# A CIN recommender tower: the mask column moved into G, layer 2 in blocks, and part of a contraction split in three fp32r products

### What is the reference?

```python
e  = jnp.stack([tbl_f[ids[:, f]] for f in range(64)], axis=1)      # [512, 64, 16]
def _cin_layer(x0, xi, W):                                          # W: [64*Fi, 128]
    return jnp.einsum('bid,bjd,ijn->bnd', x0, xi, W.reshape(64, Fi, 128))
h, outs = e, []
for W in (W0, W1, W2):                                              # Fi = 64, 128, 128
    h = _cin_layer(e, h, W); outs.append(h)
sums = jnp.concatenate(outs, axis=1).sum(axis=-1)                   # [512, 384]
...
# sums with dense_ctx (16 columns): 400 -> 512 -> 256 -> 1 (relu, relu), all float32
```

### Which lines change?

- The mask's column is a 65th "field" of the block-diagonal operand: `half_mask` for the high part, zeros for the low one. `g_product` gives 65 fields of G (260 columns, not 256), the 65th of which is h1's sum; the separate mask product (float32, 128x8) and two copies by ScalarE are gone.
- The first half of layer 2 runs as 32 fields behind slot 123 and 32 behind the last quad, where it was 11 fields behind each of slots 122 to 126 and 9 behind 127.
- In group 4, the contractions of the eight odd tiles 1 to 15 are three fp32r products of halves; ScalarE makes the high half of z, VectorE the low one, two steps later, and both halves of W0's tiles are made once (slots 41 and 44).
- Two quads each of tiles 2, 3 and 4 go from D to V.
- The last of three additions W0a + W0b (5 tiles) moves behind group 0, to slot 6; group 0 contracts those five tiles with both parts.
- Group 2's row selection, its steps and one low half of W1 are moved by a slot or two, the last `g_product` between quads by one (11 to 12).

```diff
-    "FDPDPVPDPDPDPDPD",      (tiles 2, 3, 4)
+    "FDPDPVPDPVPDPVPD",
-LOW_AT = [1, 3, 14, 18, 20, 7, 9, 11]
+LOW_AT = [1, 3, 16, 18, 20, 7, 9, 11]
-BASE_AT = [None, 2, 11]
-W0_SUM_AT = 8
+BASE_AT = [None, 2, 10]
+W0_SUM_SLOT = 6
-HEAD = [None, 4, -1, 5, 0]
+HEAD = [None, 4, -2, 5, 0]
-G_SLOT = [15] * (TILES - 1) + [11]
+G_SLOT = [15] * (TILES - 1) + [12]
-L2_FROM = 122
-L2_STEP = 11
+L2_AT = 123
+SPLIT = list(range(1, NT0 - 1, 2))
+SPLIT_GROUP = NG - 1
+ZHBUFS = 4
+LO_LAG = 2
+W0_HI_SLOT, W0_LO_SLOT = 41, 44
...
# GpSimd, once: the 65th field of both buffers
+            for out, op in ((bd_hi, ALU.mult), (bd_lo, ALU.subtract)):
+                both = half_mask[:].unsqueeze(1).to_broadcast([P, 2, TS // 2])
+                nc.gpsimd.tensor_tensor(out[:, :, :, F], both, both, op).then_inc(bd_ready, 1)
...
# ScalarE
+            def z_high(n):
+                e, g, zi = SPLIT.index(n), SPLIT_GROUP, SPLIT_GROUP * NT0 + n
+                wait_product(act, g, n)
+                if e >= ZHBUFS:
+                    act.wait_ge(z_used, zi - (n - SPLIT[e - ZHBUFS]) + 1)
+                copy(z_hi[:, e % ZHBUFS, 0:WIDTH[g]], z[:, zi % ZBUFS, 0:WIDTH[g]], z_hi_ready)
...
+                if s == W0_HI_SLOT:
+                    for part in range(len(W0_PARTS)):
+                        act.wait_ge(w0_sum[part], 1)
+                    copy(w0_hi[:], w0[:, 1:NT0 - 1:2, :], w0_hi_ready)
+                for n in SPLIT:
+                    if s == STEP_SLOT[SPLIT_GROUP][n]:
+                        z_high(n)
...
-                    copy(h1sum[:, 0:S - TS], small[:, 0:S - TS], h1sum_part)
...
-            copy(h1sum[:, S - TS:], sum_last, h2sum_ready)
...
# VectorE
+            def z_low(n):
+                e, g, zi = SPLIT.index(n), SPLIT_GROUP, SPLIT_GROUP * NT0 + n
+                dve.wait_ge(z_hi_ready, e + 1)
+                if e >= ZHBUFS:
+                    dve.wait_ge(z_used, zi - (n - SPLIT[e - ZHBUFS]) + 1)
+                buf, cols = e % ZHBUFS, slice(0, WIDTH[g])
+                nc.vector.tensor_tensor(z_lo[:, buf, cols], z[:, zi % ZBUFS, cols], z_hi[:, buf, cols].bitcast(F32),
+                                        ALU.subtract).then_inc(z_lo_ready, 1)
...
-                if n == W0_SUM_AT:
-                    w0_add(2)
...
+                if s == W0_SUM_SLOT:
+                    dve.wait_ge(z_used, NT0)
+                    w0_add(2)
...
+                if s == W0_LO_SLOT:
+                    dve.wait_ge(w0_hi_ready, 1)
+                    nc.vector.tensor_tensor(w0_lo[:], w0[:, 1:NT0 - 1:2, :], w0_hi[:].bitcast(F32), ALU.subtract).then_inc(w0_lo_ready, 1)
...
+                for n in SPLIT:
+                    if s == STEP_SLOT[SPLIT_GROUP][n + LO_LAG]:
+                        z_low(n)
...
# TensorE, contract
+                if g == SPLIT_GROUP and n in SPLIT:
+                    e = SPLIT.index(n)
+                    pe.wait_ge(z_lo_ready, e + 1)
+                    pe.wait_ge(w0_lo_ready, 1)
+                    hi, lo = z_hi[:, e % ZHBUFS, 0:WIDTH[g]], z_lo[:, e % ZHBUFS, 0:WIDTH[g]]
+                    nc.tensor.matmul(out, w0_hi[:, e, :], hi, start=first, stop=False)
+                    nc.tensor.matmul(out, w0_lo[:, e, :], hi, start=False, stop=False)
+                    nc.tensor.matmul(out, w0_hi[:, e, :], lo, start=False, stop=last).then_inc(z_used, 1)
+                    return
...
+                if g == 0 and n in range(*W0_PARTS[2]):
+                    nc.tensor.matmul(out, w0[:, n, :], moving, start=first, stop=False)
+                    nc.tensor.matmul(out, w0b_sb[:, n - 1, :], moving, start=False, stop=last).then_inc(z_used, 1)
+                    return
...
# TensorE, g_product
-                nc.tensor.matmul(sum_last if t == TILES - 1 else small[:, t * TS:(t + 1) * TS], h1[:, t % 2, :], mask_sb[:], start=True, stop=True).then_inc(g_ready, 1)
...
# TensorE, layer 2
-                for i in L2_FIELDS.get(s, ()):
-                    if i == 0:
-                        l2_free()
-                    layer2(0, i)
-
-            if len(L2_LATE) == F:
-                l2_free()
-            for i in L2_LATE:
+                if s == L2_AT:
+                    l2_free()
+                    for i in range(L2_SECOND):
+                        layer2(0, i)
+
+            for i in range(L2_SECOND, F):
                 layer2(0, i)
```

More of the change, by code:

```diff
@@ L37 @@
 BLOCK = 32
+FG = F + 1
 GROUPS = [[0], [1], [2, 3], [4, 5], [6, 7]]
@@ L76 @@
     "FPDPDPDPPDPVDPVD",
-    "FDPDPVPDPDPDPDPD",
-    "FDPDPVPDPDPDPDPD",
-    "FDPDPVPDPDPDPDPD",
+    "FDPDPVPDPVPDPVPD",
+    "FDPDPVPDPVPDPVPD",
+    "FDPDPVPDPVPDPVPD",
     "FDPDPVPDPDPDQDQD",
@@ L178 @@
     CHUNKS_AT.setdefault(min(k for k in range(WHOLE_QUADS, 2 * QUADS) if k % QUADS * QUAD // CH == c), []).append(c)
-L2_FIELDS = {s: range(min(F, (s - L2_FROM) * L2_STEP), min(F, (s - L2_FROM + 1) * L2_STEP)) for s in range(L2_FROM, SLOTS)}
-L2_LATE = range(min(F, max(0, SLOTS - L2_FROM) * L2_STEP), F)
 W2_SLOT, W2_STEP, W2_LATE = 24, 5, 7
@@ L225, in tower @@
         ones = sb("ones", [1, S])
-        mask_sb = sb("mask_sb", [P, TS])
         half_mask = sb("half_mask", [P, TS // 2])
@@ L235, in tower @@
         w2_sb = sb("w2_sb", [P, F, N])
-        gbuf = sb("gbuf", [P, F, S])
+        gbuf = sb("gbuf", [P, FG, S])
         z = sb("z", [P, ZBUFS, WIDE])
+        z_hi = sb("z_hi", [P, ZHBUFS, WIDE], F32R)
+        z_lo = sb("z_lo", [P, ZHBUFS, WIDE], F32R)
+        w0_hi = sb("w0_hi", [P, len(SPLIT), N], F32R)
+        w0_lo = sb("w0_lo", [P, len(SPLIT), N], F32R)
         h0_hi = sb("h0_hi", [P, 2, WIDE], F32R)
@@ L243, in tower @@
         xs_lo = sb("xs_lo", [P, TILES, F], F32R)
-        bd_hi = sb("bd_hi", [P, 2, TS // 2, F], F32R)
-        bd_lo = sb("bd_lo", [P, 2, TS // 2, F], F32R)
+        bd_hi = sb("bd_hi", [P, 2, TS // 2, FG], F32R)
+        bd_lo = sb("bd_lo", [P, 2, TS // 2, FG], F32R)
         acc_d = sb("acc_d", [P, 2, QUAD * N])
@@ L252, in tower @@
         h0sum = sb("h0sum", [P, S])
-        h1sum = sb("h1sum", [P, S])
         h0_whole = sb("h0_whole", [P, P])
@@ L291, in tower @@
         z_used = sem("z_used")
+        w0_hi_ready = sem("w0_hi_ready")
+        w0_lo_ready = sem("w0_lo_ready")
+        z_hi_ready = sem("z_hi_ready")
+        z_lo_ready = sem("z_lo_ready")
         h0_whole_ready = sem("h0_whole_ready")
@@ L314, in tower @@
         h2turned = sem("h2turned")
-        h1sum_part = sem("h1sum_part")
         h2sum_ready = sem("h2sum_ready")
@@ L342, in tower @@
         select_a, select_b = select[:, 0, :], select[:, 1, :]
-        g_halves = [gx[:, 0:TS // 2 * F], small[:, 512 - TS // 2 * F:]]
+        g_halves = [gx[:, 0:TS // 2 * FG], small[:, 512 - TS // 2 * FG:]]
         l2_out = [l0bank[:, 0:N], l0bank[:, N:2 * N]]
-        g_last = [yq[:, bank, 0:TS // 2 * F] for bank in G_LAST_BANK]
+        g_last = [yq[:, bank, 0:TS // 2 * FG] for bank in G_LAST_BANK]
+        h1sum = gbuf[:, F, :]
         lin1_out = [gx[:, 0:S]] + [yq[:, bank, 0:S] for bank in LIN1_BANK[1:]]
         h2_out, lin2_out, y_out_bank = l0bank[:, 2 * N:2 * N + S], small[:, 512 - P:], yq[0:1, G_LAST_BANK[1], 0:S]
-        sum_last = yq[:, G_LAST_BANK[0], 512 - TS:]
         dense_rows = [slice(m * BLOCK, m * BLOCK + D) for m in range(H1 // P)]
@@ L433, in _ @@
                 if c == 0:
-                    sp.dma_start(mask_sb[:], mask).then_inc(masks_in, 16)
-                    sp.dma_start(half_mask[:], mask2).then_inc(masks_in, 16)
+                    sp.dma_start(half_mask[0:F, :], mask[0:F, 0:TS // 2]).then_inc(masks_in, 16)
+                    sp.dma_start(half_mask[F:P, :], mask2[F:P, :]).then_inc(masks_in, 16)
             def bring_base(g):
@@ L485, in block_diagonal @@
                 if t >= 2:
-                    pool.wait_ge(g_ready, t - 1)
+                    pool.wait_ge(g_ready, 2 * (t - 1))
                 pool.wait_ge(xs_lo_ready, g + 1)
                 for out, in_ in ((bd_hi, xs_hi), (bd_lo, xs_lo)):
-                    nc.gpsimd.tensor_tensor(out[:, t % 2], in_[:, t:t + 1, :].bitcast(F32).to_broadcast([P, TS // 2, F]),
+                    nc.gpsimd.tensor_tensor(out[:, t % 2, :, 0:F], in_[:, t:t + 1, :].bitcast(F32).to_broadcast([P, TS // 2, F]),
                                             half_mask[:].unsqueeze(2).to_broadcast([P, TS // 2, F]), ALU.mult).then_inc(bd_ready, 1)
@@ L589, in g_out @@
             def g_out(t):
-                act.wait_ge(g_ready, t + 1)
+                act.wait_ge(g_ready, 2 * (t + 1))
                 for half in range(2):
                     s0 = t * TS + half * TS // 2
-                    copy(gbuf[:, :, s0:s0 + TS // 2].rearrange("p i s -> p s i"), g_halves[half].rearrange("p (s i) -> p s i", i=F),
+                    copy(gbuf[:, :, s0:s0 + TS // 2].rearrange("p i s -> p s i"), g_halves[half].rearrange("p (s i) -> p s i", i=FG),
                          g_taken)
@@ L600, in g_out_last @@
```

(56 more changed lines are left out.)

### Where does the old version spend its time?

One profiled execution on the slowest core, in us unless ns is written; L12 is line 12 of the kernel. 1 busy time (PEld: TensorE's weight loads), 2 busy tenths in 40 slices (PEclk: granted clock), 3 DMA queues, 4 the chain that ended last, 5 costly groups with the idle time before them and its releaser, 6 DMA issues.

```text
span 174.3 us, 3299 instructions; the slowest of 8 cores (171.3 to 174.3 us)
## 1 busy us (share of the span) xinstructions
PE 162.0 (93%) x967; PEld 121.9 (70%) x967; DVE 137.5 (79%) x442; ACT 103.3 (59%) x354; POOL 96.3 (55%) x105
## 2 busy tenths in 40 slices
PE   6938999989499899999999999999999999989994
PEld 3417843757388587787888788878878867756893
DVE  1037688793999969999988999999785999988502
ACT  2031179986823468983776698657587939950201
POOL 3781088889866347689933614353439771980000
PEclk9995799999999999999999999999999999999999
DMA  4888996266334869398588985896685458000000
GB/s 66 247 201 243 273 271 193 43 100 113 64 64 74 147 132 200 83 184 162 127 166 156 190 176 114 170 171 132 118 175 115 88 96 295 2 2 4 0 4 4
DMA packets 16086, 22.50 MB, mean 129 GB/s; under 512 B 3075, under 2 KB 9028, under 8 KB 16068
## 3 DMA queue, kind: packets, MB, share of 16 engines
q0 software_dynamic: 6208, 9.70, 33.9%
q1 hardware_dynamic: 9860, 12.58, 26.1%
HBM read 12.31 MB, written 0.00 MB: 71 GB/s over the span
## 4 chain that ended last, share of the span: by engine, by line
PE 72%; DVE 13%; issue 5%; DMA 4%; ACT 3%; POOL 2%; DVEq 0%; ACTq 0%
PE l0bank L918 16%; PE yq L959 14%; PE yq L960 13%; PE yq L961 13%; PE l0bank L966 4%; DVE acc_d L762 4%; PE yq L956 4%; DMA raw<-tables_dram,idx 3%; PE gx L997 2%; POOL raw L472 2%; DVE z L395 2%; DVE w_lo L687 1%; PE small L999 1%; DMA ids_sb<-ids_dram 1%; ACT acc_p L585 1%
## 5 line engine op out<-in xcount | busy, mean ns | idle before, releaser
L585 ACT ACTIVATE tmp<-yq,xs 128x128 f32<-128x128 f32 x224 | 63.2, 405 | 21.5 <-PE yq L961 18.1
L762 DVE SCALAR_TENSOR_TENSOR acc_d<-yq,xs,acc_d 128x128 f32<-128x128 f32 x188 | 52.2, 340 | 4.9 <-PE yq L961 3.8
L959 PE MATMUL yq<-w_hi,h_hi 128*128 128x512 f32 x117 | 55.9, 478 | 0.0
L499 POOL DMA_DIRECT2D acc_p<-tmp x36 | 32.8, 911 | 36.9 <-ACT tmp L585 29.9
L960 PE MATMUL yq<-w_lo,h_hi 128*128 128x512 f32 x117 | 46.0, 393 | 0.0
L961 PE MATMUL yq<-w_hi,h_lo 128*128 128x512 f32 x117 | 45.9, 392 | 0.0
L918 PE MATMUL l0bank<-z,w 128*128 128x256 f32 (+1 forms) x170 | 41.6, 360 | 4.6 <-DVE z L395 4.3
L472 POOL DMA_INDIRECT raw<-tables_dram,idx x32 | 36.7, 1146 | 15.7 <-PE l0bank L918 7.7
L918 PEld LDWEIGHTS l0bank<-z,w 128*128 128x128 f32 x170 | 29.6, 207 | 13.7 <-issue 5.6
L959 PEld LDWEIGHTS yq<-w_hi,h_hi 128*128 128x128 f32 x117 | 22.0, 188 | 5.4 <-issue 1.0
L961 PEld LDWEIGHTS yq<-w_hi,h_lo 128*128 128x128 f32 x117 | 22.0, 188 | 5.0
(11 more groups left out here) (119 smaller groups left out, 170.4 us busy)
## 6 DMA issues: line engine op xcount, KB each, us to landing
acc_p<-tmp POOLq DMA_DIRECT2D x36, 256.0 KB, 3.7
w_sb<-w_dram SPq DMA_DIRECT2D x8, 512.0 KB, 6.9
w_sb<-w_dram SPq DMA_DIRECT2D x16, 256.0 KB
gbuf<-w0b_dram SPq DMA_DIRECT2D x3, 320.0 KB, 8.3
w<-w0a_dram SPq DMA_DIRECT2D x2, 384.0 KB, 4.4
w<-wt_dram SPq DMA_DIRECT2D x3, 256.0 KB
raw<-tables_dram,idx POOLq DMA_INDIRECT x32, 3.9
z<-wt_dram SPq DMA_DIRECT2D x2, 256.0 KB
```

The lines of the kernel that those rows point to most:

```text
L499: nc.gpsimd.dma_start(acc_p[:, t % 2, chain, :], tmp[:, TMP_INDEX[k] % TMPS, :], accum_op=ALU.add).then_inc(pool_add[chain], 16)
L585: ins = nc.scalar.activation(out[:, m * N:(m + 1) * N], yq[:, k % YBANKS, m * N:(m + 1) * N], ACT.Copy, scale=xs[:, t, i:i + 1])
L762: ins = nc.vector.scalar_tensor_tensor(out=acc[:, cols], in0=yq[:, k % YBANKS, cols], scalar=xs[:, t, i:i + 1], in1=acc[:, cols], op0=ALU. ...
L959: nc.tensor.matmul(bank, h0_hi[:, g % 2, lhs], w1_hi[:, rhs], start=True, stop=False)
```

### What were the times without the change?

| what | value |
|---|---|
| time, median of 3 runs | 176.27 us (175.21 to 176.31) |
| profiled execution: time, span of its slowest core | 176.06 us, 174.3 us |
| PE (TensorE) busy | 162.0 us, 93% |
| DVE (VectorE) busy | 137.5 us, 79% |
| ACT (ScalarE) busy | 103.3 us, 59% |
| POOL (GpSimd) busy | 96.3 us, 55% |
| chain that ended last: PE, DVE, issue | 72%, 13%, 5% |

### What was expected?

The prediction took TensorE as the bound over most of the span, with VectorE just as full from 98 to 115 us. It summed -2.6 - 0.8 - 0.5 + 1.0 + 0.7 = -2.2 us to 174.1 us, 80% between 171.8 and 176.8.

### What happened to the run time?

| | before | after |
|---|---|---|
| time, median (4 runs each) | 175.97 us (175.21 to 176.31) | 179.41 us (178.31 to 180.28) |
| profiled execution: time, span of its slowest core | 176.06 us, 174.3 us | 178.31 us, 176.5 us |

The account below looks back on a forecast made before the run.

Parts of the forecast that it names:

- Eight mask products of 0.32 us, -2.6 us: TensorE's queue behind G: eight mask products leave, each holding the chain for 0.32 us; -2.6 us.
- Four breaks less in layer 2, -0.8 us: Layer 2's first half breaks into the quads once, not five times; four breaks less at 0.19 us each, -0.8 us.
- The split, -0.5 us: Split contractions: three fp32r products take 0.36 us where one contraction takes 0.43; 8 x 0.07 = -0.5 us.
- VectorE's low halves in tile 4, net +0.7 us: Tile 4, VectorE full: some five subtractions of 0.4 us, less two cheaper quads, +1.2 us, partly hidden; counted +0.7 us.
- The way to the other side that the text named: ScalarE's high halves and VectorE's low halves wait on each other: eight steps, 4.8 us back, 178 us; slower by over 1%: 0.13.
- Group 0 contracts five tiles twice, +1.0 us: Group 0: contracting five tiles twice adds 1.8 us, but VectorE's 0.82 us addition no longer delays products; counted +1.0 us.
- The quads moved from VectorE to ScalarE: Tile 4: two quads cheaper for VectorE by about 0.4 us each, set against its new subtractions.

### Why was the prediction wrong?

It forecast 174.1 us, a little faster, with 171.8 to 176.8 as its range; the kernel took 179.41 us.

**The main cause.** The change moved VectorE, ScalarE, GpSimd and TensorE against each other, and two stretches that had been free of loss got one; the sum had no term for either.

First, splitting part of the layer 0 contraction into high and low halves made GpSimd late. In the seventh tile (tile 6) an addition of GpSimd began 7.6 us behind the tile's first quad and not 5.8, just when VectorE began an addition with two inputs in SBUF; VectorE's instruction of 0.48 us took 1.96, and eight quads took 8.9 us and not 6.8. With the split alone taken back these eight quads took 6.6 us and GpSimd's addition began at 5.8 us again. The way there, as the trace has it: ScalarE, which makes the high halves of z, waited for VectorE's products (3.6 us in four waits), did its own quads of tiles 4 and 5 later, and GpSimd takes what ScalarE makes. That run took out VectorE's low halves as well, so the part of ScalarE's waits in it was read and not tested.

Second, TensorE ran out of work for 2.1 us before the last G product, and the granted clock fell to 0.54 and 0.61 in the windows behind it, near the lower of its two levels, so that the second half of layer 2 took 5.1 us on the median core and up to 6.1, and not 3.4.

With 14 unread products in that wait the kernel took 176.97 us; with GpSimd's operands of tile 6 made twelve slots later as well it took 175.44 us, against 175.37 us for the kernel before. So these two losses, together as large as all that the kernel lost, are why it got slower. That it is level without them, and not 2.2 us faster, is the forecast's own terms: removing the mask product brought 1.3 us and not 2.6, breaking less often in layer 2 nothing and not 0.8, and group 0 cost 0.4 us more than counted in this execution.

Two sections of the Trainium skill bear on this. SBUF — State Buffer, section "Who interferes with whom", states that a VectorE instruction with two SBUF inputs contends with a GpSimd instruction that reads SBUF, for ports that only one of them can hold at a time. The traces agree: VectorE's addition took 1.96 us beside GpSimd's and 0.41 to 0.48 otherwise, and its scaling of a quad, with one input from PSUM, lost nothing. TensorE: Matmul & The Clock Gate, section "HAM oscillation — how this bites in real kernels", tells of waits that bring the clock down and of work that then starts at the lower level. The traces agree in kind: 5.30 us behind the wait against 3.63 us with the wait filled, for the same 128 records.

**Step by step.**

- "Eight mask products of 0.32 us, -2.6 us": too large. Alone, the 65th column took 0.20 to 0.26 us off a tile, 1.3 us off the stretch from the first quad to the end, and 0.9 us off the time (ratio 0.995). The 0.32 us was a piece of the chain of the kernel before; in its timeline the next product starts 0.24 us behind the mask product, since the records overlap:

```profile
114.16 0.39 PE L999 MATMUL small<-mask_sb,h 128*128 128x8 f32 x2
...
114.40 0.68 PE L918 MATMUL l0bank<-z,w 128*128 128x256 f32 x2
```

- "Four breaks less in layer 2, -0.8 us": nothing. With the first half in pieces of eleven fields again, the last G product came at the same moment, 142.5 us behind the first quad against 142.4. VectorE, which had five quads left, set it; the blocks turned TensorE's share into one idle piece of 2.1 us, and that cost the clock. The prediction did not ask which engine ends last in the tail.
- "The split, -0.5 us, and VectorE's low halves in tile 4, net +0.7 us": both were sized about right (tile 5 was shorter by 0.36 us with the split than with the mask alone; tile 4 took 16.5 us with it and 15.8 without). Missed was what it does to GpSimd further on: +2.3 us in eight quads of tile 6 between the kernel without the split and the one with it.
- The way to the other side that the text named had the right coupling, ScalarE waiting for VectorE, and put its cost at the wrong place: eight steps of 0.6 us on TensorE. TensorE waited for low halves 0.8 us at most in all, on any core. By its own numbers that case gives 174.1 + 4.8 = 178.9 us and not 178; that this lies near the 179.41 measured is luck.
- "Group 0 contracts five tiles twice, +1.0 us": about right. From VectorE's first product to the first quad it took 1.4 us more, and about 0.8 us more when all kernels that contract twice are compared with all that contract once. Cores differ more than that (7.4 to 8.9 us in the kernel after): the longest two have the lower clock for twice as long at the start. With the addition back in its old place alone the kernel took 179.41 us again: 0.9 us came back in group 0, and was lost to a clock that fell on five cores and in tiles 4 and 6.
- The quads moved from VectorE to ScalarE were counted at about 0.8 us for tile 4 and did more: without them tile 4 took 1.3 us longer and the kernel 180.03 us.
- The clock was left out of the sum. The rows for the kernel before show it at 1.00 from 21.5 us on, on its slowest core; whether it would stay so with TensorE waiting in the tail was not asked.

### What carries over to other kernels?

In a kernel whose TensorE is busy for over 90% of the span and VectorE for 80%, an edit that takes work off TensorE also shifts the others against it: list ahead of it which VectorE and GpSimd instructions read two SBUF inputs, and how far apart they run now. Before work is gathered into blocks near the end, find the engine that sets the last hand-over; if it is another, the gathered work leaves a hole in TensorE and may cost the clock of all that follows. A hole that can't be closed can be filled with products that nobody reads: fourteen of them were worth 2.4 us here.

### What did the runs show of the hardware?

- A wait of TensorE of 2.1 us, behind windows in which it was 98% and 100% busy, was followed by a granted clock of 0.54 and 0.61; filled with unread products, it stayed at 1.00 there on all eight cores. In five kernels with waits of 2.0 to 2.9 us at this place the clock fell on 39 of 40 cores. In the kernel with layer 2 in pieces it fell on two cores behind a wait of only 0.5 to 0.6 us, and stayed on six with the same wait.
- A 128x256 addition of VectorE took 0.41 us with no GpSimd addition beside it, 0.48 us when it began in the last 0.2 us of one, and 1.96 us when GpSimd's 1.61 us addition began beside it. A 128x512 one took 0.69 and, beside GpSimd's, 2.11 us. Scaling from PSUM into SBUF (four instructions, 1.12 us) was not held up.
- Layer 2's float32 products, with 32 columns of weights, took 0.028 us a record in a row of 128. In the kernel before, a piece of 22 records held the chain for 0.79 us, 0.036 a record.
